# Expert numbers read one per step, and ten dummy products ahead of the first expert tile

**Trace summary.** The page is one execution under the profiler, slowest core; times in us unless marked ns, Lnnn a source line. Parts: engine busy times, 40 slices in busy tenths (PEclk is TensorE's granted clock), DMA queues, the critical chain, the costliest instruction groups (busy, mean ns, idle before and its releaser), DMA issues.

```text
span 371.9 us, 6346 instructions
## 1 busy us (share of the span) xinstructions
PE 301.0 (81%) x1953; PEld 250.2 (67%) x1953; DVE 248.7 (67%) x656; ACT 204.2 (55%) x435; POOL 156.0 (42%) x120
## 2 busy tenths in 40 slices
PE   0879999898968999898989993099899989999600
PEld 0368665455448898796768883088888989989500
DVE  2288678889375476724998999276767667676415
ACT  1476777697375345236557674146656656656400
POOL 7600014145300152000157888506667767667720
PEclk9989989999999999999999999569999999999955
DMA  5398997001289100400125376216768777787497
GB/s 152 95 345 273 323 327 243 2 0 49 65 248 392 40 3 0 86 0 2 28 78 163 139 224 248 84 59 120 125 121 127 129 128 121 132 131 123 58 227 258
DMA packets 47131, 50.83 MB, mean 137 GB/s; under 512 B 5036, under 2 KB 45420, under 8 KB 47100
## 3 DMA queue, kind: packets, MB, share of 16 engines
q1 hardware_dynamic: 38540, 39.42, 34.0%
q0 software_dynamic: 8560, 11.02, 18.1%
HBM read 28.02 MB, written 22.40 MB: 136 GB/s over the span
## 4 chain that ended last, share of the span: by engine, by line
PE 45%; DMA 13%; DVE 12%; issue 11%; POOL 11%; ACT 6%; POOLq 0%; SPq 0%; DVEq 0%; ACTq 0%
PE bank L1301 35%; POOL slots_d L568 9%; DMA sum_d<-y,dest 5%; DMA slot_rows<-slots_d 3%; PE bank L1595 2%; DMA sums_in<-sum_d 2%; DVE g_sb L1057 2%; PE bank L1619 1%; POOL wgath L510 1%; PE bank L1404 1%; ACT exd L662 1%; PE bank L1629 1%; PE bank L1630 1%; DVE kx L964 1%; PE bank L1620 1%
## 5 line engine op out<-in xcount | busy, mean ns | idle before, releaser
L578 POOL DMA_INDIRECT sum_d<-y,dest x47 | 73.0, 1554 | 44.3 <-ACT y L848 22.9
L568 POOL DMA_INDIRECT slots_d<-rows,slot x32 | 40.0, 1250 | 12.8 <-issue 9.4
L1301 PE MATMUL bank<-e_gu_h,e_in_h 128*128 x94 | 35.1, 374 | 0.4 <-DVE e_in_l L1218 0.4
L1595 PE MATMUL bank<-consts,slot_rows 128*128 128x128 f32 x94 | 19.3, 287 | 17.3 <-DMA slot_rows<-slots_d 17.3
L519 POOL TENSOR_TENSOR ex<-ex,rtotal 128x512 f32<-128x512 f32 x8 | 8.4, 1049 | 57.4 <-DVE rtotal L985 57.4
L1301 PE MATMUL bank<-e_gu_l,e_in_h 128*128 x94 | 31.0, 330 | 0.0
L1301 PE MATMUL bank<-e_gu_h,e_in_l 128*128 x94 | 31.0, 330 | 0.0
L840 ACT ACTIVATE sil<-bank 128x176 f32<-128x176 f32 x47 | 14.9, 317 | 26.6 <-PE bank L1301 26.6
L848 ACT ACTIVATE y<-bank,wd 128x256 f32<-128x256 f32 x47 | 22.3, 475 | 9.7 <-PE bank L1630 9.7
L1218 DVE TENSOR_TENSOR e_in_l<-bank,e_in_h 128x256 fp32r<-128x256 f32 x47 | 19.6, 417 | 9.1 <-ACT e_in_h L836 8.9
L1595 PEld LDWEIGHTS bank<-consts,slot_rows 128*128 128x128 f32 x94 | 11.8, 146 | 19.0 <-DMA slot_rows<-slots_d 18.7
(11 more groups left out here) (273 smaller groups left out, 1039.2 us busy)
## 6 DMA issues: line engine op xcount, KB each, us to landing
slot_rows<-slots_d SPq DMA_DIRECT2D x47, 144.0 KB, 2.5
slots_d<-fill SPq DMA_DIRECT2D x5, 1152.0 KB, 12.5
e_gu<-in_e_gu SPq DMA_DIRECT2D x8, 704.0 KB, 10.2
sum_d<-fill SPq DMA_DIRECT2D x3, 1152.0 KB, 12.9
dnA<-in_e_dn SPq DMA_DIRECT2D x2, 1024.0 KB, 7.7
sums_in<-sum_d SPq DMA_DIRECT2D x2, 1024.0 KB, 7.4
sgu<-in_s_gu SPq DMA_DIRECT2D x10, 128.0 KB, 2.3
res<-in_x SPq DMA_DIRECT2D x2, 512.0 KB, 4.5
```

The lines of the kernel that those rows point to most:

```text
L568: pool.indirect_dma_start(slots_d, bass.IndirectOffsetOnAxis(slot[:, i * TOPK + k:i * TOPK + k + 1], 0), rows[:, i, :], None, bounds_check ...
L578: pool.indirect_dma_start(sum_d[s % SUMS], bass.IndirectOffsetOnAxis(dest[:, s % RING:s % RING + 1], 0), y[:, s % RING, :], None, bounds_c ...
L1301: ins = MM(out, a_, b_, start=start and j == 0, stop=stop and j == len(parts) - 1, **kw)
L1595: ins = TR(bank[2 + s % 2][:, P * k:P * k + P], slot_rows[:, s % RING, P * k:P * k + P], I)
```

**Old kernel.**

| what | measured |
|---|---|
| median of the timed runs | 376.13 us |
| busy: PE, VectorE, ScalarE, GpSimd | 301.0, 248.7, 204.2, 156.0 us |
| TensorE has nothing to do, last product of the shared expert to first expert tile | about 226.6 to 241.97 us |
| last of the 32 scatters: GpSimd starts it, its DMA lands | 237.46, 239.94 us |
| granted TensorE clock, 229 to 231, 231 to 233, 235 to 245 us | 1.00, 0.60, 0.50 |
| granted TensorE clock, 245 to 248, 248 to 249, 250 to 340 us | 0.50, 0.76, 1.00 |
| last `turn_act` of the expert loop | 348.9 us |
| GpSimd's sends, 250 to 352 us: 45 of them, mean each; idle between them | 1.55 us; 43.7 us |
| of that idle: waits for y, for an earlier send's DMA, "issue" | 22.9 (13.5 of it before the first), 13.3, 7.5 us |
| PE's idle time, 250 to 350 us: before `turn_act` ("issue"), before `turn_in` (load's DMA) | 4.5 us in 10 times, 1.5 us in 4 times |
| one tile's load, issue to landing, on the chain late in the loop | 3.25 to 3.48 us |
| a send's DMA on the chain | 3.67 to 3.87 us |

**Task.**

```python
logits = h @ router_w.T
probs = softmax(logits)
top_vals, top_idx = jax.lax.top_k(probs, K)          # K = 4 of E = 16
top_vals = top_vals / maximum(top_vals.sum(-1), 1e-09)
comb = zeros((N, E)).at[arange(N)[:, None], top_idx].add(top_vals)
g = einsum('nh,ehi->eni', h, w_gate)                  # H = 256, I = 176
u = einsum('nh,ehi->eni', h, w_up)
y = einsum('eni,eih->enh', silu(g) * u, w_down)
routed = einsum('enh,ne->nh', y, comb)
shared = silu(h @ sh_gate) * (h @ sh_up) @ sh_down
return routed + sigmoid(h @ sh_gate_w) * shared
```

**Patch.** Expert numbers are now read three at first and then one in every step, three steps ahead. Ten products of a bf16 identity with 512 columns, whose result nobody reads, are issued on TensorE after 30 of the 32 scatters have landed, before `turn_in(0)`; to make that wait possible the last two scatters have a semaphore of their own. `bf_ready` is merged into `cond_ready`.

```diff
-            sp.wait_ge(scattered, 16 * TILES * TOPK)
+            sp.wait_ge(scattered[0], 16 * (TILES * TOPK - 2))
+            sp.wait_ge(scattered[1], 32)
...
-                                            rows[:, i, :], None, bounds_check=SLOTS - 1).then_inc(scattered, 16)
+                                            rows[:, i, :], None, bounds_check=SLOTS - 1).then_inc(
+                                                scattered[i * TOPK + k >= TILES * TOPK - 2], 16)
...
-            V.tensor_copy(ident_b[:], K["ident"]).then_inc(bf_ready, 1)
+            V.tensor_copy(ident_b[:], K["ident"]).then_inc(cond_ready, 1)
...
-                    pe.wait_ge(bf_ready, 4)
+                    pe.wait_ge(cond_ready, 8)
...
             pe.wait_ge(who_ready, 1)
             pe.wait_ge(shared_added, 4)
-            experts = list(experts_of(0, PIPE0 + RING))
+            experts = list(experts_of(0, 3))
+            pe.wait_ge(s_act_ready, 2 * len(SHC))
+            pe.wait_ge(scattered[0], 16 * (TILES * TOPK - 2))
+            for i in range(WARM):
+                MM(bank[0][:, :], ident_b[:], spread(causal_b[:], 1, HEADS), start=True, stop=True)
             turn_in(0)
             turn_in(1)
...
                 if s < SLOT_TILES:
                     gate_up(s)
-                if s % RING == PIPE0 + 1 and s + RING - 1 < SLOT_TILES:
-                    experts.extend(experts_of(s + RING - 1, min(RING, SLOT_TILES - s - RING + 1)))
+                if s + 3 < SLOT_TILES:
+                    experts.extend(experts_of(s + 3, 1))
                 if 1 <= s <= SLOT_TILES:
```

More of the change, by code:

```diff
@@ L33 @@
 IB = IM - P
+WARM = 10
 SH = 704
@@ L304, in program @@
         cond_ready, rms_ready, hn_ready = map(sem, ("cond_ready", "rms_ready", "hn_ready"))
-        bf_ready, zero_set, m_zero = map(sem, ("bf_ready", "zero_set", "m_zero"))
+        zero_set, m_zero = map(sem, ("zero_set", "m_zero"))
         wqkv_hi, wqkv_lo, wu_hi, wu_lo, wg_scaled, wgd_hi, wgd_lo, ab_hi, ab_lo = map(
@@ L324, in program @@
             sem, ("h1T_mm", "h1T_hi", "h1T_lo", "lgT_mm", "lgT_kept", "lg_mm", "lg_ready"))
-        lgx_ready, lge_ready, member_ready, rank_mm, rank_read, slot_ready, who_ready, scattered = map(
-            sem, ("lgx_ready", "lge_ready", "member_ready", "rank_mm", "rank_read", "slot_ready", "who_ready",
-                  "scattered"))
+        lgx_ready, lge_ready, member_ready, rank_mm, rank_read, slot_ready, who_ready = map(
+            sem, ("lgx_ready", "lge_ready", "member_ready", "rank_mm", "rank_read", "slot_ready", "who_ready"))
+        scattered = [sem(f"scattered{r}") for r in range(2)]
         sgu_mm, s_silu_ready, s_act_ready, s_act_hi, s_act_lo, sdn_f, sdn_mm, shared_added = map(
@@ L903, in _ @@
             dve.wait_ge(ld_const, 16)
-            V.tensor_copy(ident_b[:], K["ident"]).then_inc(bf_ready, 1)
-            V.tensor_copy(causal_b[:], K["causal"]).then_inc(bf_ready, 1)
-            V.tensor_copy(before_b[:], K["before"]).then_inc(bf_ready, 1)
-            V.memset(ones_b[:], 1.0).then_inc(bf_ready, 1)
+            V.tensor_copy(ident_b[:], K["ident"]).then_inc(cond_ready, 1)
+            V.tensor_copy(causal_b[:], K["causal"]).then_inc(cond_ready, 1)
+            V.tensor_copy(before_b[:], K["before"]).then_inc(cond_ready, 1)
+            V.memset(ones_b[:], 1.0).then_inc(cond_ready, 1)
             def on_batches(i):
```

**After the run.** Run time went down by 1.0%.

The changed kernel takes 373.38 us (median of 12), against 377.8 us for the kernel before in 12 runs of the same comparison. The ratio is 0.9899 (95% interval 0.9875 to 0.9923), a gain of 1.0%, or 3.8 us (the two medians by themselves lie 4.4 us apart). Forecast were 367.0 us from 376.1 us, a gain of 9.1 us.

A forecast was written before the change was run, and what follows sets the result against it. TensorE was taken to bound the kernel from the first loaded tile to the last. 376.1 us less 2.5 us (clock) and 6.6 us (single reads) gave 367.0 us, 8 times in 10 between 363.5 and 372.5 us.

The forecast's parts named there:

- The direction and the first effect of both parts: Faster by over 1% (chance 0.84); dummy products end before the first tile lands at 241.9 us, single reads leave no gap.
- The fear that a read costs something in every step: Tile loop: fixed read cost of 0.3 us in 43 steps, 13 us against 9 gained, 380 us; slower by over 1%: 0.05.
- the pace after the change: Tile loop, steps 3 to 43: from 2.23 us a step to 2.08 us, gaining 0.15 x 44 = 6.6 us.
- The ring: Tile loop: the ring of buffers closes over a load (3.4 us) and a send (3.8 us) at 2.05 us a tile.
- removed stalls are gained: Tile loop: four reads in a row starve TensorE, 0.60 us in 10 places; single reads were to gain 6.6 us.
- the clock's 2.5 us: Head of the tile loop: clock up near 241.5 us, first gate and up products and transposes faster, 2.5 us gained.
- The forecast's milder miss: Tile loop: loads and sends hold the pace at 2.2 us, leaving only the clock's gain, 372.5 us; no separate chance given.

**Why the prediction was wrong.**

The main cause of the measured outcome: the single reads removed TensorE's stalls, but the tile loop stayed at 2.24 us a tile, because a narrow ring of buffers holds that pace by itself; with that ring widened from four places to eight it was 2.09 us. And the faster clock at the head of the loop was hidden by the other engines' splits of the down weights. Of 9.1 us forecast 3.8 us came (ratio 0.9899, interval 0.9875 to 0.9923). "Pace" is the time of a step of the tile loop, which handles one tile, from step 3 to step 43 of one profiled execution.

- **The direction and the first effect of both parts held.** The ten dummy products took 4.43 us, ended ahead of the first tile's landing, and the granted clock was 1.00 from 245 to 250 us where it had been 0.50 up to 248 us. Single reads left no idle time ahead of the turning of the product (`turn_act`), where reads of four had left 4.5 us between 250 and 350 us. The fear that a read costs something in every step was unfounded: most steps take 2.00 us.
- **Step that failed, the pace after the change.** The forecast put it at 2.08 us a tile; it was 2.24 us. The ring was in the forecast, as a load of 3.4 us and a send of 3.8 us that close at 2.05 us a tile, and that term was mis-sized. TensorE works in order: the down product of tile 6 stands behind the turning of tile 9. Its send frees a place for the weights and destinations of tile 10, and picking those frees the buffer for the load of tile 14. So the loop closes over five tiles (9 to 14), and it takes 11.24 us, or 2.25 us a tile, where 2.05 us would leave 10.25 us. The send and the load took 3.78 and 3.40 us in it, as forecast; the other 4.06 us are TensorE's products, ScalarE's y, GpSimd's issue of the send and VectorE's pick. With eight places in place of four for the picked weights and destinations, the pace fell to 2.09 us and the kernel to 369.42 us (ratio 0.9836, interval 0.9770 to 0.9902, which just overlaps with that of the change).
- **Step that failed, that removed stalls are gained.** TensorE's stalls of 4.5 us on the reads gave way to waits for loads, up from 1.5 to 4.3 us. Either of the two holds the loop near 2.2 us by itself: the pace was 2.23 us with reads of four and four places, 2.24 us with single reads and four places, 2.18 us with reads of four and eight places, and 2.09 us with single reads and eight places. So neither cure is worth what the forecast gave the first, 6.6 us, while the other stands. Each pace is of one execution, and the four runs of the last kernel spread over 4 us, so the sizes are rough.
- **Step that failed, the clock's 2.5 us.** The forecast summed TensorE's products alone. Between the turning of the first tile and its first product on VectorE (`act`) stand 0.94 us of ScalarE's and 2.27 us of VectorE's splits of the last down weights, whatever the clock, and the head gained only 0.35 us from the dummy products. The dummy products alone gave a ratio of 0.9992 (0.9954 to 1.0030). With these splits done between the last scatter and the first tile, the dummy products shortened the head by 2.00 us: the size of the forecast was about right at the head, the path was wrong. That these 2.00 us reach the end of the kernel is not shown.
- **A slip in a rival.** The forecast's milder miss, that loads and sends hold the pace, is nearest to what happened. It was priced at 372.5 us as the clock's gain alone, but 376.1 - 2.5 is 373.6 us. That the measured 373.38 us lies so near to it is chance, as the clock's gain did not come.
- **What carried the gain.** The reads alone gave 0.9931 (0.9900 to 0.9962), about 2.6 us. The pair of traces does not show it, since the profiled execution before was faster than all 12 runs of its comparison. In which steps the timed runs gain these microseconds stays open.

**What to carry to other kernels.**

Before a stall is priced as a gain, close every ring over it, with the engine's own order as a part of the ring: which instruction must the freed buffer's consumer stand behind? And where one engine is to get faster for a short stretch, list what the others do in that stretch: work such as these splits hides the gain, and it may fit into an idle time ahead of the stretch. When such work is moved, look whether GpSimd issues indirect DMAs at the new place.

**What the runs showed of the hardware.**

A scatter that GpSimd started 0.11 us behind the first of a row of VectorE's subtractions of two SBUF tiles (128x1024, float32 to fp32r) did not go ahead until the last of them had ended. It took 0.98 us alone, 3.10 us beside two such subtractions of 2.34 us together, and 5.36 us beside four of 4.61 us, and it ended 0.86 to 0.87 us behind the last of them each time. The kernel before pays for two of them too: 2.12 us just ahead of the last two scatters. Neither every order nor every such instruction does it. In the kernel before, a scatter started at 196.62 us, 0.16 us ahead of a subtraction of 0.88 us, took 0.98 us; and one started at 231.48 us took 0.98 us beside the split `dnB_r` (96x1024, VectorE's SCALAR_TENSOR_TENSOR, its two tiles in SBUF too), which ran from 231.41 to 232.73 us. What sets that split apart stays open. The Trainium skill, page "SBUF — State Buffer", section "Who interferes with whom", says that a VectorE instruction with two SBUF inputs contends with a GpSimd instruction that reads SBUF; the subtractions agree, the split `dnB_r` does not. The same section infers that such an instruction leaves the generation of DMA descriptors alone; for this indirect scatter, whose offsets lie in SBUF, the measurement differs. Whether it is the reading of the offsets that waits is not shown.

Four register reads of expert numbers in a row left TensorE idle for up to 0.6 us, one read in a step left no gap ahead of `turn_act`. That the six products queued ahead of the read hide its time is the likely reason, and not shown by itself. The Trainium skill, page "DMA: Bandwidth & Descriptors", section "Latency and other measured facts", gives about 600 ns as the floor of a `tensor_load`; that these reads are such loads is not shown, and no row here has the duration of a single one.
